# Sorting edges by source without gaps, and gathering their rows into shared places

### What is the reference?

```python
edge_index = stack([src, dst])
x = layernorm(x + L0(x))   # xt[src] * norm -> sum by dst, relu; the same again on h6; then a product
x = layernorm(x + L1(x))   # gate, and a sum by dst of scalars h[src] * dis[src] * dis[dst]
x = layernorm(x + L2(x))   # silu(W1 [x[src], x[dst]] + b1) -> sum by src; GRU cell
x = layernorm(x + L3(x)):
    ew = rsqrt(out_deg)[row] * rsqrt(in_deg)[col]          # col = src, row = dst, with self loops
    y_forward  = segment_sum((x @ W_f.T)[row] * ew, col)   # rows of dst summed by src
    y_backward = segment_sum((x @ W_b.T)[col] * ew, row)   # rows of src summed by dst
```

### Which lines change?

The sort by source no longer starts each block at a fresh column: 832 columns without gaps. What the third pass needs tile by tile is made behind it: the columns (`s_idx`, `s_loc`) are transposed, stored to memory as rows, fetched again by an index for each tile, masked outside the tile's first and last place, and transposed back, all inside the dense stage. The unmasked columns are stored too and loaded again before the GRU stage. The fourth pass is then done by the function of the fifth: 832 gathers into 64 shared places, with one loop of SyncE that passes on what landed and what is free, and ScalarE in place of SyncE issuing the loads of a block's own rows.

```diff
-        SLOTS = T + 1
+        PLACES = 64
+        SETS, ROW_TURNS = PLACES // GROUP, J // PLACES
+        COLUMNS = ROW_TURNS * PLACES
+        SLOTS = COLUMNS + 1
-        HALF = 445
+        HALF = (SLOTS + 1) // 2
 @@ sync
+            sp.wait_ge(S["tiles_turned"], 4)
+            sp.dma_start(src_rows_dram.rearrange("(g p) n -> p g n", p=P), src_rows.rearrange("p g w n -> p g (w n)")).then_inc(S["locs_out"], 16)
+            sp.dma_start(s_idx_dram[:, 0:COLUMNS], s_idx[:, 0:COLUMNS]).then_inc(S["locs_out"], 16)
+            sp.wait_ge(S["slot_w_ready"], 1)
+            sp.dma_start(loc_dram.rearrange("(g p n) -> p g n", p=P, n=P), slot_w.rearrange("p (g n) -> p g n", n=P)).then_inc(S["locs_out"], 16)
...
             sp.wait_ge(S["gru_in"], 80)
+            sp.dma_start(s_idx[:, 0:COLUMNS], s_idx_dram[:, 0:COLUMNS]).then_inc(S["x2_rest"], 16)
...
+            for k in (2, 3):
+                with sp.Fori(0, ROW_TURNS) as i:
+                    for g in range(SETS):
+                        sp.wait_ge(gd[g % RING], ...)
+                        sp.sem_inc(S["rows_landed"], GROUP)
+                        sp.wait_ge(S["mm"], i * PLACES + before_pass(k) + 8 + g * GROUP)
+                        sp.sem_inc(S["rows_free"], 1)
 @@ gpsimd
             pool.sem_inc(S["s_ready"], 1)
+            pool.wait_ge(S["locs_out"], 32)
+            pool.wait_ge(S["win_d_ready"], 2)
+            for g in range(TG):
+                pool.indirect_dma_start(out=src_rows[:, g, :, :].rearrange("p w n -> p (w n)"), out_offset=None, in_=src_rows_dram,
+                                        in_offset=bass.IndirectOffsetOnAxis(ap=win_i_s[:, g:g + 1], axis=0)).then_inc(S["win_d_in"], 16)
+            pool.wait_ge(S["win_d_in"], 32 * TG)
+            for upper, lower in ((by_row(end_row), slots), (slots, by_row(first_row))):
+                link(pool.tensor_tensor(inside, upper, lower, ALU.subtract))
+                link(pool.tensor_scalar(inside, inside, 0.0, 1.0, ALU.max, ALU.min))
+                link(pool.tensor_tensor(rows, rows, inside, ALU.mult))
+            link(pool.tensor_scalar(rows, rows, 1.0, None, ALU.subtract))
+            link(pool.tensor_copy(slot_w.rearrange("p (g n) -> p g n", n=P), rows))
+            pool.sem_inc(S["slot_w_ready"], 1)
+            pool.wait_ge(S["tiles_turned"], 8)
...
-            gathers_by_groups(fwd_dram, before_pass(2))
+            for k, table in ((0, fwd_dram), (1, bwd_dram)):
+                with pool.Fori(0, ROW_TURNS) as i:
+                    for u in range(PLACES):
+                        ...
+                        pool.indirect_dma_start(out=packed[:, u, :], out_offset=None, in_=table, ...)
 @@ tensor
-            with pe.Fori(2, PAIRS - 1) as i:
+            for first, last, beside in ((2, 9, turn_columns), (9, 17, turn_tiles)):
+                with pe.Fori(first, last) as i:
+                    d1_pairs(i, (True, True, True))
+                beside()
+            with pe.Fori(17, PAIRS) as i:
                 d1_pairs(i, (True, True, True))
-            turn_places()
-            d1_pairs(PAIRS - 1, (True, True, True))
...
-            scatter_pass(3, 2, blk_s, 0)
-            packed_pass(blk_d, OCT % 3)
+            packed_pass(2, blk_s, 0)
+            packed_pass(3, blk_d, OCT % 3)
 @@ scalar
-            slot_rows_out()
+            for first, last, beside in ((0, 3, columns_to_rows), (3, 7, rows_to_tiles)):
+                with act.Fori(first, last) as i:
+                    ...
+                beside()
...
+            def own_block(n):
+                act.wait_ge(S["f_out"], n + 2)
+                act.dma_start(hq[:, 0, 0:P], dense_rows(fwd_dram, n)).then_inc(pair["fin_in"][0], 16)
+                act.dma_start(hq[:, 0, P:D], dense_rows(bwd_dram, n)).then_inc(pair["fin_in"][0], 16)
 @@ vector
+            def rows_of_tiles():
+                for g in range(TG):
+                    for to, c0 in ((first_row, 0), (end_row, 1)):
+                        link(dve.scalar_tensor_tensor(ge[:, 0:NB - 1], sm["t_incl"][:, 1:NB], tile_no[:, g:g + 1], counts[:, c0:c0 + NB - 1], ALU.is_le, ALU.mult,
+                                                      accum_out=to[:, g:g + 1]))
...
+            rows_of_tiles()
             second_pass()
```

More of the change, by code:

```diff
@@ L132, in build @@
     xd_dram = nc.dram_tensor("x_and_degree", [N, D + 1], F32).ap()
+    src_rows_dram = nc.dram_tensor("records_by_src", [TG * P, 2 * P], F32).ap()
+    s_idx_dram = nc.dram_tensor("columns_by_src", [P, J], F32).ap()
     loc_dram = nc.dram_tensor("places_in_block", [TG * P * P], BF16).ap()
@@ L183, in build @@
         code_f = [spare(2 * SLOTS + TC * k, T) for k in range(3)]
-        HALF = 445
+        HALF = (SLOTS + 1) // 2
         halves = ((0, HALF), (HALF, SLOTS))
         wc = spare(0, 1536).rearrange("p (k n) -> p k n", k=2)
-        row_scratch = [spare(1536 + TILES * k, TILES)[0:1, :] for k in range(2)]
+        row_scratch = [spare(1536 + TILES * k, TILES) for k in range(2)]
         GRU_AT = 1536 + 2 * TILES
@@ L211, in build @@
         dst_lo, dst_hi = (spare(2 * SLOTS + 3 * TC + T * k, T).bitcast(BF16).rearrange("p (t r) -> p t r", r=2) for k in range(2))
-        diffs = [spare(2 * SLOTS + 3 * TC + T * k, T) for k in range(2)]
+        diffs = [spare(2 * SLOTS + 3 * TC + T * k, COLUMNS) for k in range(2)]
         ring = whole[:, BIG:BIG + 2 * RING * (D + 1)]
@@ L223, in build @@
         gbuf = ring[:, 0:RING * (D + 1)].rearrange("p (r f) -> p r f", f=D + 1)
-        last_rows = ring[:, 0:SPAN * P].rearrange("p (r f) -> p r f", f=P)
+        src_rows = ring[:, 0:TG * 2 * P].rearrange("p (g w n) -> p g w n", g=TG, w=2)
         msg = ring[:, RING * (D + 1):].rearrange("p (r f) -> p r f", f=D + 1)
@@ L227, in build @@
         high_k = [ring[:, RING * (D + 1) + 445 * k:RING * (D + 1) + 445 * (k + 1)].bitcast(F16)[:, 0:SLOTS] for k in range(3)]
-        slot_w = ring[:, 0:TC // 2].bitcast(BF16)
+        SLOT_W = RING * (D + 1) + 2 * D
+        slot_w = ring[:, SLOT_W:SLOT_W + TC // 2].bitcast(BF16)
         h7t = ring[:, 8 * D + 8:10 * D + 8].rearrange("p (q n) -> p q n", q=2)
@@ L284, in build @@
                                 for a, w in ((0, 6), (24, 2), (32, 1)))
-        place_of_tile = d_norm[0:1, 0:TILES].bitcast(I32)
+        LANES = (32, 0)
+        place_of_tile = [d_norm[a:a + 1, 0:TILES].bitcast(I32) for a in LANES]
         stage_i = sb("stage_i", [P, WIDE, RING], I32)
@@ L324, in build @@
         zeros = gate_bc
-        rows_needed = gate_rows[0:1, 0, 0:TILES // GROUP].bitcast(I32)
+        rows_needed = [gate_rows[a:a + 1, 0, 0:TILES // GROUP].bitcast(I32) for a in LANES]
         assert E <= ROW_TURNS * PLACES * P <= J * P and PLACES - 4 * GROUP >= NB - 1
@@ L353, in build @@
         THIRD_BASE = 16 * (FIRST_USES + OCT)
-        landed_before = lambda k, r: THIRD_BASE + (GROUP * 16 * (FULL_TURNS + (r < REST_GROUPS)) if r < GROUPS else 0) + 16 * OCT * (k - 3)
-        STAGED = [0] + [OCTETS - WIDE + OCT * k for k in range(4)]
+        ROW_OCTETS = COLUMNS // RING
+        STAGED = [0] + [OCTETS - WIDE + OCT * k for k in range(3)] + [OCTETS - WIDE + OCT * 2 + ROW_OCTETS]
         blocks_in, blocks_out = ([sem(f"blocks_{n}{q}") for q in range(2)] for n in ("in", "out"))
@@ L608, in _ @@
                 sp.wait_ge(pair["tab_out"][q], STATES + 32 * PAIRS)
[L609 to L618, removed]
+            for k in (2, 3):
+                with sp.Fori(0, ROW_TURNS) as i:
+                    for g in range(SETS):
+                        sp.wait_ge(gd[g % RING], i * (GROUP * 16 * SETS // RING) + packed_before(k, g % RING) + GROUP * 16 * (g // RING + 1))
+                        sp.sem_inc(S["rows_landed"], GROUP)
+                        sp.wait_ge(S["mm"], i * PLACES + before_pass(k) + 8 + g * GROUP)
+                        sp.sem_inc(S["rows_free"], 1)
             with sp.Fori(0, PAIRS - 1) as i:
@@ L702, in gathers @@
                 some(FULL_TURNS, REST)
[L704 to L720, removed]
             pool.wait_ge(S["wt_stored"], 80)
@@ L774, in by_128 @@
                 link(pool.tensor_tensor(low, whole, low, ALU.add))
-            whole, code_hi, code_lo = code_f
+            whole, code_hi, code_lo = (code[:, 0:COLUMNS] for code in code_f)
             link(pool.tensor_scalar(whole, diffs[1], 0.5, -1.0, ALU.mult, ALU.add))
@@ L780, in _ @@
             link(pool.tensor_tensor(diffs[0], diffs[0], code_hi, ALU.add))
-            link(pool.tensor_scalar(s_idx[:, 0:T], diffs[0], 0.0, None, ALU.max))
+            link(pool.tensor_scalar(s_idx[:, 0:COLUMNS], diffs[0], 0.0, None, ALU.max))
             link(pool.tensor_scalar(code_hi, code_hi, 0.0, float(P), ALU.min, ALU.mult))
-            link(pool.tensor_tensor(s_loc[:, 0:T], code_lo, code_hi, ALU.add))
-            link(pool.memset(s_idx[:, T:TC], 0.0))
-            link(pool.memset(s_loc[:, T:TC], 0.0))
+            link(pool.tensor_tensor(code_lo, code_lo, code_hi, ALU.add))
```

(193 more changed lines are left out.)

28 lines of the change are left out of this document (11 added, 17 removed).

### What does the profiler show before the change?

How to read it: one execution, slowest core, us unless ns; L and a number is a source line. 1 busy time by engine, 2 the same in 40 slices (tenths; PEclk the granted TensorE clock), 3 DMA queues, 4 the chain that set the end, 5 groups by cost and what they waited for, 6 DMA issues and landing times. The chain is left out here.

```text
span 6808.9 us, 111877 instructions
## 1 busy us (share of the span) xinstructions
PE 4876.8 (72%) x21932; PEld 3382.9 (50%) x21933; DVE 4031.9 (59%) x9378; ACT 2223.2 (33%) x4073; POOL 4255.5 (62%) x4429
## 2 busy tenths in 40 slices
PE   5566666669999997998999987984555554555553
PEld 3433333347777765876666655553333333333332
DVE  7766677567777778986777776772332222332224
ACT  4433333348888872023333333550000000000000
POOL 0277777757777773005777776007777777777774
PEclk9877777789999998579999999995555555555555
DMA  2333333353333330433444335212221113111112
GB/s 86 83 106 106 106 106 106 105 155 102 103 103 103 103 104 14 139 130 124 122 123 122 119 105 120 70 50 65 66 65 52 53 52 51 52 52 52 53 52 71
DMA packets 325900, 604.67 MB, mean 89 GB/s; under 512 B 88253, under 2 KB 194288, under 8 KB 325626
## 3 DMA queue, kind: packets, MB, share of 16 engines
q0 software_dynamic: 182592, 463.57, 24.5%
q1 hardware_dynamic: 143162, 139.72, 6.5%
HBM read 546.50 MB, written 56.46 MB: 89 GB/s over the span
## 5 line engine op out<-in xcount | busy, mean ns | idle before, releaser
L697 POOL DMA_INDIRECT big<-h_table,stage_i x880 | 853.7, 970 | 317.7 <-PE bank L1111 193.1
L715 POOL DMA_INDIRECT big<-fwd_table,stage_i x880 | 830.4, 944 | 324.7 <-issue 266.8
L749 POOL DMA_INDIRECT big<-x_and_degree,stage_i x888 | 841.6, 948 | 270.5 <-issue 193.7
L1090 PE MATMUL bank<-big,oh 128*128 128x257 f32 x1776 | 695.6, 533 | 439.0 <-DVE acc L2142 422.7
L842 POOL DMA_INDIRECT big<-bwd_table,stage_i x832 | 786.6, 945 | 259.8 <-issue 252.9
L1490 ACT ACTIVATE big<-big 128x889 f16<-128x889 f16 x840 | 874.0, 1041 | 208.2 <-PE bank L1122 167.2
L1038 PE MATMUL bank<-big,oh 128*128 128x128 f32 x1760 | 455.5, 440 | 559.6 <-DMA big<-fwd_table,stage_i 559.6
L2090 DVE TENSOR_TENSOR acc<-bank,acc 128x1024 f32 x220 | 269.5, 1225 | 940.7 <-PE bank L1038 499.6
L1122 PE MATMUL bank<-big 128*128 128x445 f16 (+1 forms) x3360 | 773.9, 352 | 0.0
L1090 PEld LDWEIGHTS bank<-big,oh 128*128 128x128 f32 x1776 | 395.6, 252 | 738.9 <-DVE acc L2142 664.4
L1069 PE MATMUL bank<-big,oh 128*128 x1760 | 447.4, 435 | 424.0 <-SPq L616 417.7
(11 more groups left out here) (459 smaller groups left out, 7939.3 us busy)
## 6 DMA issues: line engine op xcount, KB each, us to landing
acc<-places_in_block SPq DMA_DIRECT2D x74, 384.0 KB, 3.4
big<-x_and_degree,stage_i POOLq DMA_INDIRECT x888, 2.8
big<-h_table,stage_i POOLq DMA_INDIRECT x880
big<-fwd_table,stage_i POOLq DMA_INDIRECT x880
big<-bwd_table,stage_i POOLq DMA_INDIRECT x832
x_table<-big SPq DMA_DIRECT2D x25, 256.0 KB, 2.2
x_turned<-turned SPq DMA_DIRECT2D x25, 256.0 KB, 2.1
q_table<-hq SPq DMA_DIRECT2D x50, 128.0 KB
```

The costliest lines, as they stand in the source:

```text
L697: pool.indirect_dma_start(out=gbuf[:, u % RING, 0:width], out_offset=None, in_=table, in_offset=bass.IndirectOffsetOnAxis(ap=stage_i[:, v, ...
L715: pool.indirect_dma_start(out=last_rows[:, u, :], out_offset=None, in_=table, in_offset=bass.IndirectOffsetOnAxis(ap=stage_i[:, v, u % RIN ...
L749: pool.indirect_dma_start(out=first_bufs[v][:, r, 0:D + 1], out_offset=None, in_=xd_dram, in_offset=bass.IndirectOffsetOnAxis(ap=stage_i[: ...
L1090: pe.matmul(bank[u % 4][:, 0:D + 1], oh[:, r, :], first_bufs[v][:, r, 0:D + 1], start=True, stop=True).then_inc(S["mm"], 1)
```

### What were the times without the change?

| | before |
|---|---|
| time, median of 3 runs | 6804.35 us (6800.81 to 6805.61) |
| the profiled execution, time | 6810.61 us |
| the profiled execution, span | 6808.9 us |
| PE (TensorE matmul) busy | 4876.8 us, 72% |
| DVE (VectorE) busy | 4031.9 us, 59% |
| ACT (ScalarE) busy | 2223.2 us, 33% |
| POOL (GpSimd) busy | 4255.5 us, 62% |
| second pass (POOL's gathers) | about 1430 to 2575 us |
| dense stage of 25 pairs | about 2589 to 2720 us |
| fourth pass | about 4590 to 5690 us |
| fifth pass | about 5690 to 6745 us |

### What did the forecast say?

The prediction took GpSimd's gathers, 1.25 us each, to set the fourth pass's pace. Its terms, -66 (gathers and staging wait), -7 (second pass), +13 (dense stage) and +2 (reload), gave -58 us: 6746 us, range 6725 to 6772.

### Faster or slower?

New time over old: 0.9908, so faster.

The new kernel takes 6740.09 us, median of 4 runs (6737.16 to 6745.77), beside 6804.98 us before: ratio 0.9908, 95% interval 0.9896 to 0.992, 64.9 us less. Measured a second time, the ratio was 0.9906 (0.989 to 0.9923).

The account below looks back on a forecast made before the run.

Parts of the forecast that it names:

- fewer gathers in the fourth pass: Fourth pass: GpSimd's gathers set the pace at 1.25 us each, so 880 to 832 removes 48 x 1.25 = 60 us.
- The 6.8 us wait on the staging of the fifth pass: Start of the fifth pass: the 6.8 us wait on the staging copy should go, both passes then sharing one ring.
- The second pass: Second pass: sort matrices shrink from 889 to 833 columns; at most 17 us can come back, 7 us counted as gain.
- The dense stage: Dense stage: pays for added transpositions, copies out and GpSimd work, 13 us more in all.
- transpositions and copies: Dense stage: transpositions and copies out with four batches in place of one, twice, about 6 us more.
- VectorE held up by GpSimd: Dense stage: VectorE operations take longer beside GpSimd's added operations, 4 us more.
- TensorE waiting on the fetched rows: Dense stage: the second transposition waits on the fetched rows, 3 us more.
- The columns loaded again: Before the state stage: reloading the columns adds perhaps 2 us.

### Why was the prediction right, and where its sum was off?

- **Main cause: fewer gathers in the fourth pass.** The forecast took GpSimd's gathers as the pace of that pass, 1.25 us each whatever the ring, and 48 fewer as 60 us. It was right: the pass went from 1102.8 to 1040.3 us with the mean of a gather unchanged at 944 ns; 60 us of that are the gathers and some 2.8 us the first half of the staging's wait, which comes next. Putting the old fourth pass back, and keeping the gapless sort and nearly everything else, cost 60 us (ratio to the kernel before 0.9996 in place of 0.9908). Adding 64 gathers that nothing uses cost 79 us, and 79.9 us in the pass itself, against 64 x 1.25 = 80. The deeper ring and the hand-over through SyncE gave nothing of their own: a gather costs 1.25 us with either.
- **The 6.8 us wait on the staging of the fifth pass: right size, wrong reason.** The forecast put it down to the two passes' separate rings, so that it was right to count it is luck. With the old fourth pass put back, separate ring and all, the wait was 0.3 us and the DMA share at the pass's end 0.19. What had gone with the change were the 26 empty columns that the sort with gaps left at the end: each fetched row 0 in all 128 lanes, the DMA share rose from 0.18 to 0.74, and the rows landed late.
- **The term that was missing: the same late landing at the end of the third pass.** That pass used the same columns. From its last gather to GpSimd's next work the time fell from 23.8 to 13.2 us, 10.6 us that no term of the sum held. The sign was in the trace of the kernel before (DMA share 0.35, then 0.67 at less traffic). The mechanism was shown in the fourth pass: an extra turn of 64 gathers all on one row, compared with the same turn on real rows, had a share of 0.95 to 0.97 in place of 0.20 and took 16.3 us more. That it is the same in the third pass is argued from its DMA share; no run gave the third pass its old columns back.
- **The second pass: the term mis-sized.** The forecast gave 7 us for matrices of 833 columns in place of 889. ScalarE's copies and the sort's matmuls did get shorter (874.0 to 834.6 and 773.9 to 735.0 us in all), but a gather there keeps 970 ns and the 0.3 us behind it, so the pass took 1121.6 us against 1122.0 (1120.8 against 1122.8 the second time). In the kernel before all but one of the 879 pauses between gathers were already 0.3 us, so GpSimd had no wait for TensorE to win back: a TensorE at 165.5 of 170 us looked like the limit and was not. Why a gather takes 970 ns there and 944 in the fourth pass was not tried.
- **The dense stage: right in sum, its parts less so.** The forecast said 13 us (6 for transpositions and copies, 4 for VectorE held up by GpSimd, 3 for TensorE waiting on the fetched rows); it was 11.2 us. Without GpSimd's six masking operations the stage shrank from 151.0 to 143.4 us, so 7.5 us are VectorE held up; about 3.7 us are the rest; TensorE did not wait for the rows, which were ready 4.9 us early. The Trainium skill's page "SBUF — State Buffer", section "Who interferes with whom", says that VectorE and GpSimd share one pair of SBUF ports as an exclusive lock. The trace agrees: the same two VectorE operations take 0.70 us alone and 2.60 us beside GpSimd.
- **The columns loaded again.** 2 us were forecast; the stretch that holds the load grew by 0.9 and 4.3 us in two pairs of traces, but with the load left out it took 365.5 us, no less than with it (364.8 and 365.8), so no run shows a cost.

In all the forecast was -58 us and -64.9 were measured. The unforeseen 10.6 us at the end of the third pass was partly offset by the second pass's missing 7 us, and the dense stage and the load came some 3 us cheaper: the total came closer than its parts.

### What carries over to other kernels?

Where one engine issues transfers at a fixed cost each and sets the pace, count them: here 48 fewer gave 48 times that cost, and a deeper ring gave nothing. Before giving work to an engine off the critical path, ask what it shares with one that is on it; here GpSimd's masking, whose results came in time, held up VectorE and made the dense stage 7.5 us longer. Padding indices are not free: a DMA share that rises while the traffic falls is worth a look at what the last indices point to.

### What did the runs show of the hardware?

An indirect gather whose 128 indices are all the same (row 0, the only one tried) is slower than one of real rows: 1.67 us in place of 1.25, with the DMA share at 0.95 to 0.97 in place of 0.19 to 0.20 for rows of 512 bytes. GpSimd's own instruction shows nothing of it (944 ns either way); it shows only in the landings and in the DMA share. What slows it inside the DMA engines or the memory was not tried.
